# The adjacency masks of a graph-attention layer made on GpSimd, five tiles ahead, instead of on VectorE

**Profiler page.** The page is one execution under the profiler, slowest core; times in us unless marked ns, Lnnn a source line. Parts: engine busy times, 40 slices in busy tenths (PEclk is TensorE's granted clock), DMA queues, the critical chain, the costliest instruction groups (busy, mean ns, idle before and its releaser), DMA issues.

```text
span 1612.1 us, 23726 instructions
## 1 busy us (share of the span) xinstructions
PE 1356.2 (84%) x6097; PEld 757.2 (47%) x6097; DVE 1060.5 (66%) x3431; ACT 573.5 (36%) x914; POOL 73.5 (5%) x64
## 2 busy tenths in 40 slices
PE   1576767777888697979969999998999999859797
PEld 1111111114665475756645555554555555447575
DVE  7788888884545434243458888885887888753423
ACT  6665666653222501001033444334433444330100
POOL 4000000000111100000020000000000000020000
PEclk9999999999999898999979999999999999969899
DMA  2000000003344000001063333433133332570020
GB/s 50 1 0 0 0 0 0 0 0 132 118 160 194 19 0 0 0 0 41 0 134 55 74 68 79 81 75 81 27 79 84 65 74 60 228 282 0 0 58 23
DMA packets 196910, 94.48 MB, mean 59 GB/s; under 512 B 165847, under 2 KB 190454, under 8 KB 196854
## 3 DMA queue, kind: packets, MB, share of 16 engines
q1 hardware_dynamic: 196854, 93.82, 21.5%
HBM read 27.49 MB, written 25.36 MB: 33 GB/s over the span
## 4 chain that ended last, share of the span: by engine, by line
PE 73%; DVE 10%; ACT 7%; issue 4%; DVEq 4%; DMA 0%; SPq 0%; POOL 0%; ACTq 0%; POOLq 0%
PE psum L760 25%; PE psum L921 17%; PE psum L911 17%; PE psum L716 7%; ACT arena L568 5%; DVEq L1114 3%; DVE arena L1096 2%; PE psum L849 2%; PE psum L778 1%; PE psum L892 1%; PE psum L790 1%; PE psum L784 1%; DVE arena L1221 1%; DVE arena L1219 1%; ACT arena L615 1%
## 5 line engine op out<-in xcount | busy, mean ns | idle before, releaser
L760 PE MATMUL psum<-adjacency,arena 128*128 (+1 forms) x3000 | 438.9, 305 | 44.2 <-issue 15.0
L760 PEld LDWEIGHTS psum<-adjacency,arena 128*128 128x128 f16 x3000 | 294.5, 100 | 178.1 <-issue 50.2
L716 PE MATMUL psum<-arena 125*128 125x500 f16 x400 | 229.1, 606 | 110.5 <-DVE arena L1096 103.9
L911 PE MATMUL psum<-arena 128*128 (+1 forms) x800 | 319.6, 501 | 1.6 <-ACT arena L667 1.6
L921 PE MATMUL psum<-adjacency,arena 128*128 128x400 f32 x800 | 315.5, 503 | 3.4 <-DVE adjacency L1393 3.4
L568 ACT ACTIVATE arena<-psum 128x1000 f16<-128x1000 f32 x200 | 200.5, 1003 | 122.6 <-PE psum L716 122.6
L1393 DVE CUSTOM_DVE_ANT_0 adjacency<-adjacency 128x400 f32<-128x400 f32 x400 | 225.2, 572 | 16.7 <-ACT adjacency L682 6.9
L1386 DVE CUSTOM_DVE_ANT_0 adjacency<-adjacency,psum 128x400 f32<-128x400 f16 x400 | 225.8, 567 | 7.2 <-PE psum L911 4.5
L682 ACT ACTIVATE adjacency<-adjacency,arena 128x400 f32<-128x400 f32 x400 | 209.4, 614 | 46.5 <-DVE arena L1410 46.5
L921 PEld LDWEIGHTS psum<-adjacency,arena 128*128 128x128 f32 x800 | 152.1, 191 | 123.1 <-issue 6.8
L911 PEld LDWEIGHTS psum<-arena 128*128 128x128 f32 x800 | 147.5, 189 | 111.6 <-issue 3.9
(11 more groups left out here) (157 smaller groups left out, 799.1 us busy)
## 6 DMA issues: line engine op xcount, KB each, us to landing
adjacency_by_src<-adjacency SPq DMA_DIRECT2D x5, 4000.0 KB, 12.7
adjacency<-adjacency_by_src SPq DMA_DIRECT2D x2, 8000.0 KB, 23.1
x_after_l<-arena SPq DMA_DIRECT2D x10, 320.0 KB, 5.0
arena<-x_after_l SPq DMA_DIRECT2D x10, 320.0 KB, 4.7
arena<-in_x SPq DMA_DIRECT2D x8, 320.0 KB
adjacency<-adjacency_by_src SPq DMA_DIRECT2D x1, 2400.0 KB, 10.5
adjacency<-adjacency_by_src SPq DMA_TRANSPOSE x80, 4.3
out<-arena SPq DMA_DIRECT2D x4, 320.0 KB
```

The lines of the kernel that those rows point to most:

```text
L716: pe.matmul(psum[:, k % BANKS, 0:KEYS], hot_slo[:, k % HOTS // GROUP, :, k % GROUP], hot_key[:, k % HOTS, :], start=True, stop=True).then_ ...
L760: last = pe.matmul(psum[:, bank, 0:HALF], parts[:, k, tt, :], A[:, tt, ds(c * BW + h * HALF, HALF)], start=start, stop=stop)
L911: pe.matmul(psum[:, j % SBANKS, 0:SW], HT[:, j * P:(j + 1) * P], HT[:, ds(c * SW, SW)], start=True, stop=True).then_inc(s_s, 1)
```

**Timings so far.**

| | before |
|---|---|
| median of three runs | 1614.1 us (1612.74 to 1618.21) |
| profiled execution, its time / its span | 1613.92 us / 1612.1 us |
| PE busy over the span | 1356.2 us (84%) |
| DVE busy | 1060.5 us (66%) |
| ACT busy | 573.5 us (36%) |
| POOL busy | 73.5 us (5%), 64 instructions |
| chain that ended last | PE 73%, DVE 10%, ACT 7% |
| of it lines 921 and 911 (attention products) | 17% each |
| masks (line 1373), 80 on DVE | 54.2 us, 677 ns each |

**Task.**

```python
def _attention(x, row, col, n_nodes):
    scores = jnp.sum(x[row] * x[col], axis=-1)
    scores = jax.nn.leaky_relu(scores, negative_slope=0.2)
    w = jax.nn.softmax(scores, axis=0)          # over all edges
    msgs = w[:, None] * x[col]
    return jax.ops.segment_sum(msgs, row, num_segments=n_nodes)
...
for i in range(NUM_HEADS):                      # two layers of this form
    h = jax.nn.relu(x @ W0[i] + b0[i])
    heads.append(_attention(h, row, col, n))
```

**Patch.** The mask instruction leaves VectorE's stream for GpSimd's, with the same operation and shape. GpSimd runs one loop over 16 slices and five groups of five tiles, waiting for the slice's counts and for the masked scores of the tile six before its group, so it can be up to a group ahead. The half of the mask buffer now alternates across slices too (before, each slice began with the first half), and the weights wait for the load of the counts by themselves, since VectorE's mask no longer waited for it ahead of them. The rest is unchanged.

```diff
--- before.py
+++ after.py
@@ -532,6 +532,16 @@
         for c in range(BLOCKS):
             pool.tensor_tensor(G[:, blk(c), :], G[:, blk(c), :],
                                brow[:, 0, :].unsqueeze(1).broadcast_to([P, BT, D]), ALU.add).then_inc(s_xbb, 1)
+        for k in range(2 * SLICES):
+            for j in range(0, TILES, SBANKS):
+                m = TILES * k + j
+                h = (j // SBANKS + k) % 2
+                pool.wait_ge(s_ad[j // BT], 16 * (k + 2))
+                if m > SBANKS:
+
+                    pool.wait_ge(s_z, m)
+                pool.tensor_scalar(mask[:, SBANKS * h:SBANKS * (h + 1), :], Ab[k % 2][:, j:j + SBANKS, :], 1.0, None,
+                                   ALU.min).then_inc(s_mask, 1)
         for w, (a, b) in enumerate(((0, EARLY), (EARLY, NEXT), (NEXT, GONE))):
             if w == 2:
                 for c in range(BLOCKS):
@@ -1365,14 +1375,6 @@
                 dve.wait_ge(s_hl, SLICES * l + c + 1)
                 dve.tensor_scalar(HT[:, c * SW:(c + 1) * SW], psum[:, c % 4, 0:SW], bcol[:, l:l + 1], 0.0,
                                   ALU.add, ALU.max).then_inc(s_hlv, 1)
-            def edges(c, b, j):
-
-                k = SLICES * l + c
-                dve.wait_ge(s_ad[j // BT], 16 * (k + 2))
-                h = j // SBANKS % 2
-                dve.tensor_scalar(mask[:, SBANKS * h:SBANKS * (h + 1), :], Ab[b][:, j:j + SBANKS, :], 1.0, None,
-                                  ALU.min).then_inc(s_mask, 1)
-
             def masked_waits(c, j):
                 m = TILES * (SLICES * l + c) + j
                 dve.wait_ge(s_s, m + 1)
@@ -1383,13 +1385,15 @@
 
             def masked(b, j):
 
-                dve.tensor_tensor_reduce(Z[b][:, j, :], mask[:, j % (2 * SBANKS), :], psum[:, j % SBANKS, 0:SW], 1.0,
+                dve.tensor_tensor_reduce(Z[b][:, j, :], mask[:, (j + SBANKS * b) % (2 * SBANKS), :], psum[:, j % SBANKS, 0:SW], 1.0,
                                          0.0, ALU.mult, ALU.max, rowmax[:, j:j + 1]).then_inc(s_z, 1)
 
             def weights(c, b, j):
 
                 k = SLICES * l + c
                 dve.wait_ge(s_e, TILES * k + j + 1)
+                if j % BT == 0:
+                    dve.wait_ge(s_ad[j // BT], 16 * (k + 2))
                 dve.tensor_tensor_reduce(Z[b][:, j, :], Z[b][:, j, :], Ab[b][:, j, :], 1.0, 0.0,
                                          ALU.mult, ALU.add, rowsum[:, b, j:j + 1]).then_inc(s_p, 1)
 
@@ -1412,7 +1416,6 @@
             def step(c, b):
 
                 slice_peak(c)
-                edges(c + 1, 1 - b, 0)
                 masked_waits(c + 1, 0)
                 slice_top(c)
                 masked(1 - b, 0)
@@ -1422,9 +1425,6 @@
                 for j in range(TILES):
                     n = j + 2
                     if n < TILES:
-                        if n % SBANKS == 0:
-                            edges(c + 1, 1 - b, n)
-
                         masked_waits(c + 1, n)
                     weights(c, b, j)
                     if n < TILES:
@@ -1432,8 +1432,6 @@
                 slice_sum(c, b)
 
             for j in range(TILES):
-                if j % SBANKS == 0:
-                    edges(0, 0, j)
                 masked_waits(0, j)
                 masked(0, j)
             with dve.Fori(0, (SLICES - 2) // 2) as i:
```

**Effect.**

| | before | after |
|---|---|---|
| median of three runs | 1614.1 us | 1781.06 us (1777.27 to 1781.22) |
| span of the profiled execution | 1612.1 us | 1775.5 us |
| PE busy in the span | 1356.2 us | 1408.0 us |
| DVE busy | 1060.5 us | 1209.4 us |
| POOL busy | 73.5 us | 505.0 us |

What follows compares the result with a forecast made beforehand. TensorE was taken to bound the attention layers, 6.70 us per five tiles against VectorE's 5.66 us. The removed masks were worth 0 to 2 us and GpSimd's masks fitted between groups, so 1614 us, no change, range 1609 to 1645.

Steps and rivals of the forecast that it cites:

- VectorE's masks are off the path, so taking them away brings nothing: Attention layers: removing 0.71 us of VectorE masks 80 times frees 57 us on an engine with slack, worth 0 to 2 us.
- A mask on GpSimd takes 1.7 to 4.1 us, and one of about 2 us is absorbed: GpSimd's 2000 elements per mask group: 1.7 to 4.1 us estimated, within 6.70 us between groups; about 2 us fits the slack.
- VectorE has 1.75 us of slack in every group of five tiles: Steady part of the attention layers: 1.75 us of VectorE slack per group would absorb a short mask of about 2 us.
- The slower case of 1659 us: Steady groups: 2.5 us or more standing makes VectorE need 7.5 us against 6.70; 45 us over 56 groups; slower's chance 0.40.
- Two buffers give five tiles of lead, so a mask seldom comes late: GpSimd's masks in the attention layers: two buffers give five tiles of lead, so masks should seldom come late; no size given.
- The risk that the two engines keep each other out: GpSimd's mask and VectorE's two-SBUF-input weight operation exclude each other, VectorE standing for most of each mask: 45 us; slower's chance 0.40.

**Why the prediction was wrong.**

The main cause: while GpSimd makes a mask (five tiles of 128 x 400, read from SBUF), VectorE's weight operation (edge counts times exponentials, line 1393 before), which has both its inputs in SBUF, does not get done until 4.2 us after the mask's start. In a slice of 25 tiles it was held five times, 2.89 us or more each time. With the weights' second input taken from PSUM instead, and GpSimd's masks left as they were, the kernel took 1626.78 us instead of 1781.06; with a GpSimd instruction of that size and kind added to the kernel before, which no compute engine waits for, it took 1839.6 us.

- *VectorE's masks are off the path, so taking them away brings nothing*: right. TensorE was busy for all of a 34.23 us slice (granted clock 1.00; 0.98 over the whole stretch of the layers, which the prediction called full), and with the weights' second input from PSUM, so without the meetings, six slices took 205.8 us where they took 205.3 before.
- *A mask on GpSimd takes 1.7 to 4.1 us, and one of about 2 us is absorbed*: wrong in the length, and the first step that failed. It took 5.24 us with nothing in its way. The bounds came from a memset, which reads nothing, and from an addition in fp16, scaled by elements; a one-input operation was thereby taken to be no dearer than a two-input one, but at 5.24 us for 2000 elements it costs 2.6 ns an element against 2.03. That the outcome depended on this length is shown by the mask instruction cut to half, 2.7 to 2.9 us: its holds were absorbed, and the kernel took 1618.44 us, a ratio of 1.0019 (1.0009 to 1.0029), which is the forecast of no change.
- *VectorE has 1.75 us of slack in every group of five tiles*: right between the tiles, wrong for the slice as a whole. A hold of 2.89 us lengthened a steady group by only 1.13 us (6.70 to 7.83). But the 1.75 us a group, 8.75 us a slice, are not all free: they are the 3.4 us of masks that VectorE no longer makes and the 5.3 us that it sat idle, nearly all at the turn from one slice to the next, where the peak of the next slice is found and spread through TensorE. Of these 5.3 us, 3.7 remained with VectorE held up all along (a slice of 44.13 us, 40.41 of them busy). So about 5.0 us a slice could be absorbed, and the five holds came to 4 x 2.89 + 3.38 = 14.9 us. The difference, 9.9 us, is what a slice of 34.2 us grew by where TensorE's granted clock stayed at 1.00. The slower case of 1659 us had priced 56 meetings of 0.8 us; there were 70, and it left out the one at the end of each slice, which nothing covers and where TensorE waits 2.94 us.
- TensorE's clock, which the prediction left out, adds to this: at some turns TensorE went on at 1.2 GHz after its waits, and slices took up to 47.10 us. By an estimate from the slice lengths that is some 13 us in all. The six full slices of a layer, 205.3 us before, took 273.3 and 264.4 us.
- *Two buffers give five tiles of lead, so a mask seldom comes late*: right for the slices with weights, where the waits for a mask are few, and wrong for the first slice of each layer, where scores alone run at 4.1 us for five tiles and a mask takes 5.24. That lateness cost 9.7 us in the run with weights from PSUM; it is the smaller cause.
- The risk that the two engines keep each other out was named with the right mechanism and a chance of 0.40, but too small a price, 45 us, and the forecast itself put it at nothing. The Trainium skill (SBUF — State Buffer, Who interferes with whom) states that a VectorE instruction with two SBUF inputs contends with a GpSimd instruction that reads SBUF and not with one that only writes it. By that rule the traces agree: 3.45 us instead of 0.57 beside a reader, 0.572 us beside GpSimd memsets that kept it as busy (1618.74 us).

Of the 167 us some 154 thus go to the meetings, with the lower clock that came with them, and about 10 to late masks; the few that remain were not split further.

**What to carry to other kernels.**

Before moving work to GpSimd, list VectorE's instructions of that stretch with both inputs in SBUF, and price each meeting from GpSimd's length: here 2.89 us of standing for an instruction of 5.43 us, and 0.3 to 0.8 us for one of 2.90 us. Price GpSimd's instruction from a row of the same operation and type: a memset, at 0.84 ns an element, was a third as dear as this minimum with a constant at 2.6 ns. And ask of an engine's idle time what it waits for there: time saved up by running ahead can absorb a delay, but a wait for a chain of other engines at the turn of a stage (3.7 us a slice here) comes back however late the engine is.

**What the runs showed of the hardware that was not expected.**

- A one-input GpSimd operation on fp16 (minimum with a constant) cost 5.24 us for 2000 elements a partition and 2.70 us at the least for 1000: 2.6 to 2.7 ns an element, more than the 2.03 ns of an fp16 addition of two operands (2.60 us for 1280).
- GpSimd's hold on the weights ended about 1.2 us before the end that the profile records for its instruction, at either length.
- GpSimd's memsets left the weight operation alone, but lengthened VectorE's one-input fp16 mask from 677 to 955 ns (median).
- With the same waits of 2.94 us ahead, TensorE went on at 1.2 GHz at some turns (granted clock 0.66 from 1040.66 to 1050.66 us) and at full clock at others (1.00 from 1415.56 to 1425.56 us).
